# First attention of a two-layer kernel: where the rank matmuls, the positions, a copy pair and a residual sum stand

### Which function is being tuned?

```python
x = x + L0_xattn(_layernorm(x), ctx, ctx, mask, ...)      # 16 heads of 8, causal
x = x + L0_ffn(_layernorm(x), Wr, br, W1, b1, W2, b2)     # 16 experts, 2 per token
x = x + L1_xattn(_layernorm(x), ctx, mask, ...)           # 2 heads of 64
x = x + L1_ffn(_layernorm(x), ...)                        # 8 experts, 1 per token, and a shared one

def L0_ffn(x, Wr, br, W1, b1, W2, b2):
    probs = softmax(x @ Wr + br)
    w, idx = top_k(probs, 2)                 # w is then normalised to the sum 1
    h = gelu(einsum('td,edh->teh', x, W1) + b1)
    o = einsum('teh,eho->teo', h, W2) + b2
    return x + einsum('teo,te->to', o, comb)  # x here is the normalised input
```

### What does the change do?

- The ranks are written beside the attention's results in `ps_o` instead of in the upper half of `ps_t`, and their matmuls stand between the two halves of the weighted values, on TensorE. The transposes of the attention's output no longer wait for the ranks to be read.
- VectorE reads the ranks at the end of that pass, and computes the positions in the next pass, behind the second half of the softmax's input. The search for the two best experts (`best_of`) moves from the head of a pass to the same place.
- ScalarE copies the transposes for the router and for the output projection ahead of the queries and values of the next group, not behind them.
- The second norm is written by VectorE straight to the kept rows `xn_all`. GpSimd's copy to them goes away, and its sum x + norm(x) moves into the first expert stage, in which GpSimd does it behind every second store, 32 times.
- The chunks are six of 8 tiles and four of 4 instead of seven of 8 and two of 4, and there is one pass less at the end. GpSimd's sends of a pass stand ahead of its other work of that pass.

```diff
--- before.py
+++ after.py
@@ -205,12 +205,13 @@
 def layer0_attention(nc, A, R, N):
 
     NT, NG, E = TILES, GROUPS, N.experts
-    CHUNKS = [8] * 7 + [4, 4]
+    CHUNKS = [8] * 6 + [4] * 4
     FIRST = [sum(CHUNKS[:c]) for c in range(len(CHUNKS) + 1)]
     LATE = 3
     CHOOSES = {FIRST[c + 1] // 2 - 1 + LATE: c for c in range(len(CHUNKS))}
-    RANKS = {i + 2: c for i, c in CHOOSES.items()}
-    LAST = NG + LATE + 1
+    RANKED = [i + 2 if i < NG else i + 1 for i in CHOOSES]
+    PLACES = [i + 1 if i <= NG else i for i in RANKED]
+    LAST = NG + LATE
     assert FIRST[-1] == NT
 
     def place(G):
@@ -240,7 +241,7 @@
-        xn2, xnT2 = sb("xn2", [P, 2, C]), sb("xnT2", [P, GT])
+        xnT2 = sb("xnT2", [P, GT])
@@ -249,7 +250,8 @@
-        rank_ps = ps_t[:, PAIRS // 2:, :].rearrange("p j q -> p (j q)")[:, 0:(max(CHUNKS) + 1) * E].rearrange("p (t e) -> p t e", e=E)
+        first_rank = 2 * H0 * (D0 + 1) + 2 * E
+        rank_ps = ps_o[:, first_rank:first_rank + (max(CHUNKS) + 1) * E].rearrange("p (t e) -> p t e", e=E)
@@ -262,7 +264,7 @@
-        xn2_ready, x2_done, rT_done, rT_ready, l_done, l_ready = (sem(n) for n in ("xn2_ready", "x2_done", "rT_done", "rT_ready", "l_done", "l_ready"))
+        rT_done, rT_ready, l_done, l_ready = (sem(n) for n in ("rT_done", "rT_ready", "l_done", "l_ready"))
@@ -298,14 +300,6 @@
                 pool.wait_ge(var_ready, D + 1)
                 settle(pool, passed)
                 pool.tensor_tensor(rstd[:, :], var[:, :], R.minus_half[:, :], ALU.pow).then_inc(rstd_ready, 1)
-
-            def second(r):
-
-                t = bass.ds(2 * r, 2)
-                pool.wait_ge(xn2_ready, 2 * r + 2)
-                settle(pool, passed)
-                pool.tensor_tensor(x_sb[:, t, :], x_sb[:, t, :], xn2[:, :, :], ALU.add).then_inc(x2_done, 1)
-                pool.tensor_copy(K.xn_all[:, t, :], xn2[:, :, :]).then_inc(K.kept, 1)
 
             pool.memset(R.vx1[:, :, :, :], 0.0).then_inc(ones_made, 1)
             pool.memset(R.ones[:, :], 1.0).then_inc(ones_made, 1)
@@ -329,18 +323,16 @@
                     bias(i + 2)
                 if k == 1 and low >= 1 and within(i - LATE, NG):
                     inverse(p - 1)
-                if 2 * low + k >= LATE and within(i - LATE, NG):
-                    second(i - LATE)
 
             MOST, sent = 3, 0
             for i in range(LAST + 2):
-                if i <= LAST:
-                    body(i // 2, i % 2, i // 2)
-                ranked = [FIRST[c + 1] for at, c in RANKS.items() if at < i]
-                tiles = min(MOST, max(ranked, default=0) - sent)
+                placed = [FIRST[c + 1] for c in range(len(CHUNKS)) if PLACES[c] < i]
+                tiles = min(MOST, max(placed, default=0) - sent)
                 for t in range(sent, sent + tiles):
                     K.send(pool, max(c for c in range(len(CHUNKS)) if FIRST[c] <= t), t, t + 1)
                 sent += tiles
+                if i <= LAST:
+                    body(i // 2, i % 2, i // 2)
             for t in range(sent, TILES):
                 K.send(pool, max(c for c in range(len(CHUNKS)) if FIRST[c] <= t), t, t + 1)
             pool.wait_ge(K.sent, 16 * TILES * N.top)
@@ -373,13 +365,11 @@
             def second_norm(r, D, k):
 
                 dve.wait_ge(rstd_ready, D + 1)
-                if needed(r):
-                    dve.wait_ge(rT_done, r)
-                    dve.wait_ge(K.kept, r)
                 for u in range(2):
                     m = 2 * (1 - k) + u
-                    dve.tensor_scalar(xn2[:, u, :], x_sb[:, 2 * r + u, :], mv[:, m, 0:1], rstd[:, m:m + 1],
-                                      ALU.subtract, ALU.mult).then_inc(xn2_ready, 1)
+                    last = dve.tensor_scalar(K.xn_all[:, 2 * r + u, :], x_sb[:, 2 * r + u, :], mv[:, m, 0:1], rstd[:, m:m + 1],
+                                             ALU.subtract, ALU.mult)
+                last.then_inc(K.kept, 1)
 
             def scores(u):
                 return ps_s[:, :, u * PER * S:(u + 1) * PER * S].rearrange("p s (j k) -> p s j k", j=PER)
@@ -437,9 +427,6 @@
                 i = 2 * p + k
                 scored, added = within(i, NG), within(i - 1, NG)
                 routed = 2 * low + k >= LATE and within(i - LATE, NG)
-                if LATE < i <= NG + LATE:
-                    dve.wait_ge(l_ready, i - LATE)
-                    K.best_of(dve, 2 * (i - LATE - 1), place(i - LATE - 1))
                 if within(i + 2, NG):
                     norm(i + 2)
                 if within(i - 2, NG):
@@ -453,21 +440,29 @@
                     below(i, 0)
                 if routed:
                     second_norm(i - LATE, p - 2 + k, k)
-                if isinstance(i, int) and i in RANKS:
-                    c = RANKS[i]
-                    K.positions(dve, rank_ps, c, FIRST[c], CHUNKS[c])
                 if added:
                     shares(i - 1)
                 if scored:
                     peak(i, 1)
                     below(i, 1)
+                if LATE < i <= NG + LATE:
+                    dve.wait_ge(l_ready, i - LATE)
+                    K.best_of(dve, 2 * (i - LATE - 1), place(i - LATE - 1))
+                if i - 1 in CHOOSES:
+                    c = CHOOSES[i - 1]
+                    K.choose(dve, FIRST[c], CHUNKS[c])
+                for c in range(len(CHUNKS)):
+                    if PLACES[c] == i != RANKED[c]:
+                        K.places(dve, c, FIRST[c], CHUNKS[c])
                 if added:
                     add_output(i - 1)
                 if routed:
                     keep_logits(i - LATE)
-                if i - 1 in CHOOSES:
-                    c = CHOOSES[i - 1]
-                    K.choose(dve, FIRST[c], CHUNKS[c])
+                for c in range(len(CHUNKS)):
+                    if RANKED[c] == i:
+                        K.read_ranks(dve, rank_ps, c, CHUNKS[c])
+                    if PLACES[c] == i == RANKED[c]:
+                        K.places(dve, c, FIRST[c], CHUNKS[c])
             passes(body)
             K.starts(dve)
             K.slots_by_partition(dve)
@@ -530,14 +525,14 @@
                     spread(i + 1, 1 - k, range(1, PER))
                 if within(i, NG):
                     weigh(i, 0)
-                if within(i + 1, NG):
-                    qv(i + 1, 1 - k)
                 if routed:
                     act.wait_ge(rT_done, i - LATE + 1)
                     act.activation(xnT2[:, :], ps_t[:, 0:2, :].rearrange("p v q -> p (v q)"), ACT.Copy).then_inc(rT_ready, 1)
                 if within(i - 1, NG):
                     act.wait_ge(aoT_done, i)
                     act.activation(aoT[:, :], ps_t[:, 4:6, :].rearrange("p v q -> p (v q)"), ACT.Copy).then_inc(aoT_ready, 1)
+                if within(i + 1, NG):
+                    qv(i + 1, 1 - k)
                 if within(i, NG):
                     evacuate(i, 0)
             passes(body)
@@ -619,29 +614,27 @@
                 i = 2 * p + k
                 r = i - LATE
                 routed = 2 * low + k >= LATE and within(r, NG)
-                ranks = isinstance(i, int) and i in RANKS
                 if within(i, NG):
                     scores(i, k)
+                if i - 1 in RANKED and not within(i - 1, NG):
+                    pe.wait_ge(K.read, RANKED.index(i - 1) + 1)
                 if within(i - 1, NG):
                     turn(i - 1, 1)
+                    if i - 1 in RANKED:
+                        pe.wait_ge(K.read, RANKED.index(i - 1) + 1)
                     weighted(i - 1, 0, 1 - k)
+                    if i in RANKED:
+                        K.rank_matmuls(pe, rank_ps, RANKED.index(i), CHUNKS[RANKED.index(i)])
                     weighted(i - 1, 1, 1 - k)
                 if within(i + 1, NG):
                     proj_qv(i + 1, 1 - k)
-                if ranks:
-                    if RANKS[i] == 0:
-                        pe.wait_ge(earlier_made, 1)
-                        pe.wait_ge(R.later_loaded, 16 * R.later)
-                    K.rank_matmuls(pe, rank_ps, RANKS[i], CHUNKS[RANKS[i]])
                 if routed:
-                    pe.wait_ge(xn2_ready, 2 * r + 2)
+                    pe.wait_ge(K.kept, r + 1)
                     for v in range(2):
-                        last = pe.transpose(ps_t[:, v, :], xn2[:, v, :], ident[:, :])
+                        last = pe.transpose(ps_t[:, v, :], K.xn_all[:, 2 * r + v, :], ident[:, :])
                     last.then_inc(rT_done, 1)
                 if within(i - 1, NG):
                     pe.wait_ge(ao_ready, i)
-                    if ranks:
-                        pe.wait_ge(K.read, RANKS[i] + 1)
                     for u in range(2):
                         last = pe.transpose(ps_t[:, 4 + u, :], ao[:, u, :, :].rearrange("p h d -> p (h d)"), ident[:, :])
                     last.then_inc(aoT_done, 1)
@@ -651,6 +644,7 @@
                     pe.wait_ge(rT_ready, r + 1)
                     if r == 0:
```

(48 more changed lines are left out.)

### Where does the old version spend its time?

How to read it: one execution, slowest core, us unless ns; L and a number is a source line. 1 busy time by engine, 2 the same in 40 slices (tenths; PEclk the granted TensorE clock), 3 DMA queues, 4 the chain that set the end, 5 groups by cost and what they waited for, 6 DMA issues and landing times. The chain is left out here.

```text
span 1086.0 us, 28224 instructions
## 1 busy us (share of the span) xinstructions
PE 859.6 (79%) x9347; PEld 722.5 (67%) x9347; DVE 672.9 (62%) x2242; ACT 591.0 (54%) x1339; POOL 530.4 (49%) x651
## 2 busy tenths in 40 slices
PE   1798888888888861199999728878876898959997
PEld 0476676676767651199999715555556888859996
DVE  3777778877878754244444338899973646425554
ACT  1587686776867720066666527777765551113332
POOL 4022174654746547522222277777700445727776
PEclk9899899998999965599999959999998989979999
DMA  6000010110101603234444333333304114344441
GB/s 191 14 14 17 12 48 29 46 34 29 46 30 51 215 18 119 65 122 134 131 130 135 99 74 80 79 78 83 80 7 141 66 59 156 113 135 141 136 144 34
DMA packets 65775, 90.53 MB, mean 83 GB/s; under 512 B 21996, under 2 KB 45936, under 8 KB 65168
## 3 DMA queue, kind: packets, MB, share of 16 engines
q1 hardware_dynamic: 46576, 48.44, 15.0%
q0 software_dynamic: 17664, 40.41, 11.6%
q10 hardware_dynamic: 1440, 0.43, 0.3%
HBM read 52.64 MB, written 37.63 MB: 83 GB/s over the span
## 5 line engine op out<-in xcount | busy, mean ns | idle before, releaser
L1131 POOL DMA_INDIRECT f_rows_in<-f0r_xn_all,f_pos_i x128 | 126.0, 984 | 39.1 <-issue 33.1
L745 POOL DMA_INDIRECT a_got<-f_rows_out,f_pos_i x128 | 124.2, 970 | 41.7 <-issue 36.0
L1488 POOL DMA_INDIRECT out<-f1e_y,f1e_ids x80 | 83.6, 1045 | 46.0 <-DVE f1e_y L1531 26.1
L1491 POOL DMA_DIRECT2D f_rows_out<-f0e_y x80 | 43.5, 543 | 124.3 <-DVE f0e_y L1534 124.3
L512 ACT ACTIVATE a_prT<-a_ps_t 128x512 f32<-128x512 f32 x128 | 70.7, 595 | 50.3 <-PE a_ps_t L595 49.7
L1131 POOL DMA_INDIRECT f_rows_in<-f1r_xn_all,f_pos_i x64 | 62.4, 976 | 71.3 <-DVEq L1189 31.3
L595 PE MATMUL a_ps_t<-ident,a_pr 128*128 128x128 f32 x512 | 74.9, 289 | 24.7 <-ACT a_xnT L537 20.6
L1534 DVE TENSOR_TENSOR f0e_y<-f0e_ps_y,f0e_w 128x256 f32<-128x256 f32 x80 | 34.0, 425 | 90.4 <-PE f0e_ps_y L1616 90.4
L1577 ACT ACTIVATE f0e_hT<-f0e_ps_h,f0e_w 128x256 f32<-128x256 f32 x160 | 67.2, 471 | 40.5 <-PE f0e_ps_h L1606 40.4
L595 PEld LDWEIGHTS a_ps_t<-ident,a_pr 128*128 128x128 f32 x512 | 57.5, 146 | 46.0 <-issue 37.9
L1616 PEld LDWEIGHTS f0e_ps_y<-f0e_w,f0e_hT 128*128 128x128 f32 x640 | 83.9, 191 | 4.3 <-ACT f0e_hT L1577 0.2
(11 more groups left out here) (254 smaller groups left out, 2096.9 us busy)
## 6 DMA issues: line engine op xcount, KB each, us to landing
f1e_x<-f_rows_in SPq DMA_DIRECT2D x40, 272.0 KB, 2.7
f0e_x<-f_rows_in SPq DMA_DIRECT2D x80, 128.0 KB, 2.0
f_rows_out<-f0e_y POOLq DMA_DIRECT2D x80, 128.0 KB, 2.0
a_ctxT<-in_ctxT SPq DMA_DIRECT2D x64, 128.0 KB, 2.1
f_w<-in_f_w SPq DMA_DIRECT2D x16, 257.0 KB
x_sb<-in_x SPq DMA_DIRECT2D x4, 1024.0 KB, 8.1
f_w<-in_f_w SPq DMA_DIRECT2D x8, 384.0 KB, 6.3
f_rows_in<-f1r_blank SPq DMA_DIRECT2D x9, 272.0 KB, 3.6
```

What stands on the lines that cost most here:

```text
L745: pool.indirect_dma_start(got[:, n, k, :], None, N.rows_out, bass.IndirectOffsetOnAxis(ap=N.pos_i[:, k, t:t + 1], axis=0)).then_inc(arrive ...
L1131: pool.indirect_dma_start(N.rows_in, bass.IndirectOffsetOnAxis(ap=N.pos_i[:, k, t:t + 1], axis=0), self.xn_all[:, t, :], None).then_inc(se ...
L1488: pool.indirect_dma_start(rows_of_out, bass.IndirectOffsetOnAxis(ap=ids[:, n, u:u + 1], axis=0), y[:, n, u, :], None, bounds_check=B * S - ...
```

### How fast was the old version?

| what | value |
|---|---|
| time, median of 3 (lowest, highest) | 1083.69 us (1083.42, 1085.76) |
| profiled execution: its own time, its span | 1087.68 us, 1086.0 us |
| busy share of the span: TensorE, VectorE, ScalarE, GpSimd | 79%, 62%, 54%, 49% |
| mean granted TensorE clock, share of full speed | 0.918 |
| peaks of three groups in turn (VectorE L392, second half) | 262.62, 274.86, 284.82 us |
| last indirect send of the first attention ends | 452.47 us |
| first store of the first expert stage (L1491) begins | 464.43 us |
| idle time of GpSimd before the 80 stores of that stage | 124.3 us |
| one sum of the second norm on GpSimd (L307), 28 of them between 60 and 380 us | 729 ns |
| one indirect send (L1131): busy, idle before it when nothing else waits | 0.97 us, 0.30 us |

### Faster or slower?

Change in run time: -2.2%.

| | before | after |
|---|---|---|
| median (lowest, highest), 8 runs each | 1084.36 us (1083.31, 1088.33) | 1060.85 us (1059.08, 1064.85) |
| ratio of after to before, 95% interval | | 0.9782 [0.9761, 0.9804] |
| profiled execution: its own time, its span | 1087.68, 1086.0 us | 1060.45, 1058.8 us |

The kernel is 23.5 us faster by the medians, where about 44 us were forecast (from 1083.7 to 1040 us); 1060.85 us lies 4 us above the range. Three moments of the two traces split the gain of the first attention.

The account below looks back on a forecast made before the run. The prediction took a cycle of waits between TensorE, VectorE and ScalarE to set the first attention's passes, with no engine full. 1083.7 - 30 (passes) - 13 (tail) + 1 (expert sums) = 1041.7 us, stated as 1040 us, range 1024 to 1057 us.

Parts of the forecast that it names:

- the term for the passes of the first attention: First attention: removing two TensorE waits, 40.7 us of idle time in some 28.5 passes, keeps 30 us.
- the positions would cost VectorE the same: First attention: VectorE's positions cost the same but come later, behind work that TensorE doesn't wait for; no loss counted.
- the two removed waits: TensorE, first attention: 20.6 us for the router's transposes to be copied, 20.1 us for the attention's shares; both go.
- three quarters: First attention: share of TensorE's 40.7 us counted as kept, 30 us; some returns as waits of VectorE or ScalarE.
- The tail: GpSimd's last sends, until 452.47 us: about ten sends of 1.27 us move into its 10.83 us idle gap, 13 us gained.
- The sums in the expert stage: Expert stage: 32 sums of 0.73 us on GpSimd, which idles 124.3 us there; 1 us added.
- The strongest way to slower: Sums delay expert-stage stores and VectorE by 23 us, ScalarE keeps passes long: about 1095 us; slower at all, chance 0.04.
- a spared slow clock: TensorE: fewer idle stretches may spare some slow clock, so 1040 us was said instead of 1041.7 us.

### Why was the prediction wrong?

The direction was right and the size was not: 1040 us was forecast, about 44 us less, and 23.5 us came. Two errors of opposite sign stand in the term for the passes of the first attention.

**The new wait, the main cause of the shortfall.** The step that failed is that the positions would cost VectorE the same, only later, behind work that TensorE doesn't wait for, so that nothing was set down for their being late; and no term was set down for GpSimd's sends now standing ahead of its other work. The forecast asked who waits for VectorE's next instruction, and not who waits for the positions. That is GpSimd: in program order it has 12 indirect sends, one every 1.26 us, that need them, and then the inverse deviation of the second norm, which VectorE needs for that norm and TensorE for the router's transposes. Both parts of the change push it back. The positions come a pass later, so that GpSimd waited 6.39 us for them, and the sends of the odd passes now stand ahead of the deviation and not behind it, so that 12 sends still lie between the late positions and the deviation. The deviation came 24.2 us after the one before, and VectorE waited 5.7 us for it in one pass out of four. Six of these waits (4.84 to 5.84 us) are 33.5 us of VectorE's time; TensorE's share between 60 and 360 us is 22.9 us.

A kernel that differs from the changed one only in that GpSimd computes the deviation ahead of the sends in odd passes, as before the change, took 1029.78 us against 1060.85 us. Its six waits are 0.58 us, and its last peak (VectorE's maximum over the scores of the last group, which marks the end of the passes with scores) begins 36.9 us earlier. Of these, 2.2 us were there by the fifth group, before any send; the kernel with the positions a pass earlier has them too, with the same GpSimd program as the changed kernel, so they are a difference between executions and not the edit's. Two other kernels that remove the wait in other ways agree: at most four sends per pass took 1031.67 us, and the positions computed a pass earlier 1036.95 us. So it takes both parts, positions a pass later and a long run of sends between them and the deviation.

The trace before held the warning. There too 12 sends stood ahead of the deviation, and VectorE waited over 1.5 us for it in five passes (1.61 us at 295.20 us); all its waits for the deviation were 13.3 us between 60 and 380 us. So this chain had no slack. The change moved the first send from 3.1 to 7.4 us behind the last deviation, 4.3 us, and the wait grew from 1.6 to 5.7 us, 4.1 us.

**The gain of the two removed waits was set too low.** TensorE's waits for the copies and for the attention's shares were read as 40.7 us, and three quarters of them, 30 us, were counted as kept. With the new wait out of the way, the last peak began at 335.98 us against 385.38 us before the change: 49.4 us. ScalarE's copies ahead of the queries and values are 25.7 us of them: with these put back the kernel took 1055.49 us instead of 1029.78 us. TensorE's idle rows before the change had only 20.6 us for them between 60 and 380 us, in 17 passes of 28. In the others TensorE had already lost time, to the wait for the shares (3.10 us in each pass with ranks) or to VectorE's wait for the deviation (1.61 us), and found the copy done. With the copies put back and the other waits gone, TensorE waited for them in every pass, 1.15 or 1.31 us. So the rows of before showed less than the old order costs once the other waits are away. The share kept was not far from the three quarters: of 1.0 us a pass that the copies' place takes off the wait, 0.8 us a pass came back as time. The other 23.7 us of the 49.4 us came with the rest of the change (ranks, positions and search out of the way of the attention's shares, and only 6 sends between the positions and the deviation); the parts of that weren't separated.

**The tail came out as forecast in size, and only in part by its terms.** The forecast had 13 us, ten sends of 1.27 us that move into GpSimd's idle stretch. From the last peak to the end of the sends it is 53.5 us instead of 67.1 us, 13.6 us less. Eight sends fewer are left for the last run (24 instead of 32), 10.2 us. That run begins 2.1 us sooner behind the last peak (20.6 us instead of 22.7 us), and the sum and copy of the second norm no longer stand in it, 1.3 us.

**The sums in the expert stage cost nothing that shows.** 1 us had been added for them. The 32 sums took 0.74 us each there, and from the first to the last store of the stage the trace has 155.3 us before and 155.4 us after.

**The strongest way to slower** (the sums delay the stores by their 23 us while ScalarE keeps the passes long) held in neither half. Its own terms, 1083.7 + 23 - 13, give 1094 us and not 1095 us.

So the sum reads: 12.6 us from the passes (49.4 us less 36.9 us, to rounding) and 13.6 us from the tail, 26.1 us together (the last send ends at 426.37 us instead of 452.47 us), of which the medians of whole runs show 23.5 us; the profiled execution of before was 3.3 us above its median, that of after was 0.4 us below. The further 1.7 us that were allowed for a spared slow clock weren't measured by themselves; the mean granted clock of the whole kernel is 0.926 instead of 0.918.

### What carries over to other kernels?

When a result is moved to a later place, list everyone who waits for it, and then everything that stands behind those waits in their program order. The work that has slack on the engine that makes the result may have none on the engine that reads it. On an engine that issues a long run of transfers, put the short computation that others wait for ahead of the run, and cut the run so that it fits between two of them: here 12 sends, one every 1.26 us, between late positions and a short computation of GpSimd cost 31 us of the whole time. And a wait that a trace shows in some passes only can stand in all of them once the others are gone.

### What did the runs show of the hardware?

TensorE's clock fell behind the new wait. The stretches of the kernel after (window; busy time and count of PE, PEld, DVE, ACT, POOL; granted clock; DMA share; GB/s):

```profile
318.00:324.00 6.00, 5.94 (x139) 4.71 (x138) 3.96 (x12) 5.21 (x9) 4.62 (x6) 1.00 0.16 53
324.00:328.20 4.20, 0.00 (x0) 0.00 (x0) 0.37 (x2) 0.00 (x0) 3.49 (x6) 1.00 0.19 62
328.20:332.00 3.80, 3.48 (x16) 2.87 (x17) 3.70 (x11) 2.42 (x7) 2.88 (x4) 0.55 0.12 39
332.00:336.00 4.00, 4.00 (x75) 2.91 (x75) 3.56 (x12) 2.95 (x6) 1.65 (x2) 1.00 0.10 33
```

Behind 4.54 us without a matmul the granted clock is 0.55 for 3.8 us, so for most of them at its lower level of 1.2 GHz, and the eight transposes took 1.94 us instead of the 1.06 us that they take in the same kernel at 305.64 us, where the granted clock is 1.00. The Trainium skill, "TensorE: Matmul & The Clock Gate", section "What's actually happening", says that the throttled state is the default and that activity releases it; by that rule the fall behind an idle stretch is what one expects, and this trace agrees. The cost is small beside the wait. With the deviation ahead of the sends the last peak came 36.9 us earlier; the waits themselves shrank by 33.5 - 6 x 0.58 = 30.0 us, and 2.2 us were there by the fifth group already (its peak at 79.53 against 77.35 us), ahead of the first long wait. That leaves 4.7 us, about 0.8 us for each of the six. This is an estimate from above, as all else that the new order moved is in it.

GpSimd's sums beside VectorE's work in the expert stage lengthened some of VectorE's copies of weights. Their mean is 502 ns over 77 copies against 487 ns before, 1.2 us in all and off the path, while VectorE's products read from PSUM stayed at 425 ns. The trace tells the copies apart: the 15 that began 0.50 to 0.54 us behind the start of a sum, so that some 0.2 us of it were left, took 0.56 to 0.60 us, and the others of that stage 0.48 or 0.49 us, also those that began in a sum's last 0.06 us.

```profile
449.80 0.74 POOL L1500 TENSOR_TENSOR x_sb<-x_sb,f_xn_all  x1
450.48 0.48 DVE L1523 COPY f0e_w<-f_w 128x642 f32 x1
...
454.02 0.74 POOL L1500 TENSOR_TENSOR x_sb<-x_sb,f_xn_all  x1
454.52 0.60 DVE L1523 COPY f0e_w<-f_w 128x642 f32 x1
```

The Trainium skill, "GPSIMD Engine Reference", section "1. Specifications", lists GpSimd's SBUF interfaces as shared with VectorE, with contention for some kinds of VectorE's instructions; the longer copies fit that. No trace shows whether these copies are of such a kind.
